# Attention: VectorE's readings of finished pieces ahead of the step's maximum instead of behind it

**Trace summary.** How to read it: one execution, slowest core, us unless ns; L and a number is a source line. 1 busy time by engine, 2 the same in 40 slices (tenths; PEclk the granted TensorE clock), 3 DMA queues, 4 the chain that set the end, 5 groups by cost and what they waited for, 6 DMA issues and landing times. The chain is left out here.

```text
span 2976.7 us, 38007 instructions
## 1 busy us (share of the span) xinstructions
PE 2351.9 (79%) x11549; PEld 1600.6 (54%) x11550; DVE 1554.3 (52%) x2180; ACT 1264.6 (42%) x2058; POOL 1000.8 (34%) x730
## 2 busy tenths in 40 slices
PE   4767676654899992589999989654549999999996
PEld 2222222353899991233333332353349999999996
DVE  6999999733555555267676767343312222222221
ACT  4665654222555450266566665222312233332222
POOL 3789886220000003313122220027213333333332
PEclk7999998755899995799999999755569999999998
DMA  5031120349665544333222231419967777767644
GB/s 201 1 120 50 64 114 0 115 179 352 232 220 199 190 169 124 113 96 94 86 81 90 65 94 38 157 61 365 371 215 200 200 198 180 183 169 199 140 80 104
DMA packets 198075, 439.73 MB, mean 148 GB/s; under 512 B 24790, under 2 KB 62690, under 8 KB 191768
## 3 DMA queue, kind: packets, MB, share of 16 engines
q1 hardware_dynamic: 166104, 367.27, 36.0%
q0 software_dynamic: 31872, 71.26, 11.1%
HBM read 288.46 MB, written 154.09 MB: 149 GB/s over the span
## 5 line engine op out<-in xcount | busy, mean ns | idle before, releaser
L2019 PE MATMUL PS<-W,xh 128*128 x1792 | 456.1, 327 | 18.1 <-SPq L1962 18.1
L1663 DVE TENSOR_REDUCE mx<-PS 128x1 f32<-128x512 f32 x512 | 338.5, 687 | 188.0 <-PE PS L1471 187.7
L361 PE MATMUL PS<-hC,ident 128*128 128x512 f32 x512 | 276.9, 670 | 137.0 <-DVE hC L580 137.0
L1590 ACT ACTIVATE PT<-PS 128x512 f32<-128x512 f32 x512 | 292.3, 596 | 161.9 <-PE PS L1480 158.2
L1978 POOL DMA_INDIRECT Y<-ob,slots x112 | 177.0, 1581 | 461.5 <-ACT ob L2088 353.9
L2019 PEld LDWEIGHTS PS<-W,xh 128*128 128x128 f32 x1792 | 314.2, 188 | 18.5 <-issue 18.5
L254 POOL TENSOR_TENSOR dB<-Bt,du 128x1024 f32<-128x1024 f32 x128 | 300.2, 2360 | 68.2 <-DVE PS L573 66.4
L573 DVE TENSOR_TENSOR_SCAN PS<-PS,dB 128x1024 f32<-128x1024 f32 x128 | 293.8, 2295 | 27.5 <-ACT PS L486 13.2
L2019 PE MATMUL PS<-W,xl 128*128 x896 | 287.6, 321 | 0.0
L361 PEld LDWEIGHTS PS<-hC,ident 128*128 128x128 f32 x512 | 96.2, 205 | 302.4 <-DVE hC L580 223.3
L2088 ACT ACTIVATE ob<-PS,slots 128x512 f32<-128x512 f32 x112 | 77.2, 689 | 414.0 <-DMA Y<-ob,slots 211.5
(11 more groups left out here) (299 smaller groups left out, 4854.4 us busy)
## 6 DMA issues: line engine op xcount, KB each, us to landing
WX<-turnedt SPq DMA_DIRECT2D x16, 4352.0 KB, 15.1
W<-WX SPq DMA_DIRECT2D x272, 256.0 KB
w<-in_L_ffn_w_dram SPq DMA_DIRECT2D x64, 1024.0 KB, 7.3
HK<-parts SPq DMA_DIRECT2D x192, 128.0 KB, 1.8
kqT<-HK SPq DMA_DIRECT2D x128, 192.0 KB
Bt<-BCD SPq DMA_DIRECT2D x16, 1024.0 KB, 6.6
Ct<-BCD SPq DMA_DIRECT2D x16, 1024.0 KB, 4.6
rawdt<-in_L_ffn_w_down_dram SPq DMA_DIRECT2D x16, 704.0 KB, 17.5
```

What stands on the lines that cost most here:

```text
L361: last = pe.matmul(PS[:, YB, :], ident[:, :], hC[:, g % 2, j, :], start=False, stop=(r % CB == CB - 1 and j == NP2 - 1))
L1590: act.activation(a.PT[:, n % PSLOT, t, :], PS[:, 2 + u % 2, :], ACT.Exp, scale=float(HD) ** -0.5).then_inc(s.P, 1)
L1663: dve.tensor_reduce(mx[:, g % 2, t, n % GH:n % GH + 1], PS[:, u % 2, :], AX.X, ALU.max).then_inc(s.mx, 1)
L2019: last = pe.matmul(PS[:, 1 + 2 * (u % 2) + x, 0:F1], a[:, u % 2, c, :], weight(slot, at + (x * DC + c) * F1, F1), start=(c == 0 and n == 0 ...
```

**Starting point.**

| | us |
|---|---|
| median of 3 runs | 2983.89 |
| the profiled execution, its own time | 2978.28 |
| its span in the trace | 2976.7 |
| TensorE matmuls busy in the span | 2351.9 |
| VectorE busy in the span | 1554.3 |
| ScalarE busy in the span | 1264.6 |
| row maxima (line 1663), 512 of them, busy | 338.5 |

**Task.**

```python
q = (x @ Wq).reshape(b, n, N_HEADS, HEAD_DIM)
k, v = jnp.split(ctx @ Wkv, 2, axis=-1)
...
q = apply_axial_rope(q, pos_map)
k = apply_axial_rope(k, ctx_pos_map)
logits = jnp.einsum('bqhd,bkhd->bhqk', q, k) * scale
w = jax.nn.softmax(logits, axis=-1)
attn = jnp.einsum('bhqk,bkhd->bqhd', w, v)
return attn.reshape(b, n, N_HEADS * HEAD_DIM) @ Wout + bout
...
x = x + jnp.tanh(g_xattn[1]) * _L1_xattn_ref(_layernorm(x, axis=-1), ctx_1024, ...)
```

**Change tried.** In VectorE's loop the block with the step's maximum (and, behind the last one of a group, the two copies of `max_parts`) moves from the head of the step to its end, behind the readings. No other engine's program changes.

```diff
         for n in range(FIRST, LAST):
             b, slot = n // NH + 1, n % NH
             for t in range(TB):
-                if 0 <= n + LEAD < HEADS:
-                    maxima(n + LEAD, t)
-                    if (n + LEAD) % GH == GH - 1 and t == TB - 1:
-                        max_parts((n + LEAD) // GH)
                 if n % GH == 2 and t == 0 and 0 <= n // GH - 1 < HEADS // GH:
                     sums_out(n // GH - 1)
                 if n % GH == 3 and t == 1 and 0 <= n // GH - 1 < HEADS // GH:
...
                 for kind, *x in finished(TB * n + t - 1):
                     if kind == "out":
                         residual(x[0], x[1])
+                if 0 <= n + LEAD < HEADS:
+                    maxima(n + LEAD, t)
+                    if (n + LEAD) % GH == GH - 1 and t == TB - 1:
+                        max_parts((n + LEAD) // GH)
```

**Predicted.** TensorE was taken to set the attention stage's pace, with VectorE not full. A gain of 5.5 us less a cost of 3.5 made about 2 us faster: 2982.0 us, range 2974 to 2989.

**Effect.** The kernel needs nearly the same time, 0.32% less.

The changed kernel takes 2971.29 us, the median of 7 runs (2970.24 to 2978.81), against 2983.89 us before; the ratio is 0.9968, with a 95% interval from 0.9959 to 0.9978. That is about 9.5 us faster (0.32% of 2983.89); the two medians lie 12.6 us apart, but the ratio is not that of the medians. Single executions of one kernel lie up to 8.6 us apart here, and up to 13.1 us in the runs further down, and the first traces happen to be of a short execution of the kernel before (2978.28 us) and of the longest of the changed one (2978.81 us, span 2977.2 us), so the two spans can't be set against each other; the rows inside the stage can.

The account below looks back on a forecast made before the run.

Parts of the forecast that it names:

- within 0.2%: Whole kernel: about 2 us faster, a change inside 0.2% either way; chance 0.66.
- The quotient frees the values' piece: TensorE's 6.7 us in 5 waits before writing values into the shared short bank: about 5 to 6 us should go.
- The waits for maxima hardly shrink: TensorE's 15.0 us of waits for maxima hardly shrink, as VectorE's work in the neighbourhood is the same.
- The cost of 3 to 4 us: First-pass matmuls wait for later maxima: about 0.7 us in three batches, less at other residuals, tenths at swaps.
- The strongest way to the other side: VectorE's in-order waits delay maxima 0.3 us in most of 40 steps: about 2992 us; slower by over 0.2%, chance 0.17.

**Why the prediction was right in direction and too small in size.**

The kernel became 9.5 us faster (ratio 0.9968), where 2 us faster and "within 0.2%" had been called likeliest; the median of 2971.29 us lies below the predicted range from 2974 to 2989 us, and 9.5 us below 2983.89 is 2974.4 us, at its lower edge. In what follows, the stretch is that from the attention's first first-pass matmul (one of those whose row maxima VectorE takes) to its last second-pass matmul (one of those whose exponential ScalarE takes), a step is one tile of one head, a slot is a head's place among the 32 of its batch, and "at full clock" leaves out the steps in which TensorE runs at half its clock in one of the two traces compared. The main cause is the quotient of a finished group (VectorE's division of four heads' weighted sums) taken ahead of the step's maximum: with that reading alone moved, the kernel took 2971.09 us and its attention stretch was 7.7 us shorter at full clock, and with everything but that reading moved it took 2982.38 us and the stretch was 0.5 us shorter.

- **The quotient frees the values' piece: right, and a little short in size.** TensorE stood 6.7 us in 5 waits before it could write values into the bank that the quotient reads, and 5 to 6 us of them were to go. They fell to 1.7 us in 2 waits: the step at slot 27 fell from 2.8 to 1.52 us in three batches (0.2 us of that came back in the next step), the one at slot 3 only from 2.98 to 2.38 us in two. That is 4.5 us in sum (3 times 1.11 and 2 times 0.60), with the quotient alone ahead.
- **"The waits for maxima hardly shrink": this step failed.** TensorE's 15.0 us of waits for maxima were to stay, with the reason that VectorE's work in the neighbourhood is the same. The work is, its idle time isn't: where VectorE waits 0.6 us for the first-pass matmul ahead of a maximum, the quotient (0.67 us) now fills that wait and is out of the way when the next readings queue up. At slot 7 the quotient and a residual of 1.43 us had stood behind the same maximum, and TensorE waited 0.67 us for the late maxima, as the kernel before shows (VectorE's rows and TensorE's wait):

```profile
1464.71 0.69 DVE L1663 TENSOR_REDUCE mx<-PS 128x1 f32<-128x512 f32 x1 [0.61 <-PE PS L1471]
...
1465.32 0.25 DVE L1685 RECIPROCAL rden<-PS 128x16 f32<-128x16 f32 x1
...
1465.60 0.42 DVE L1686 TENSOR_TENSOR at<-PS,rden 128x256 f32<-128x256 f32 x1
...
1465.94 0.68 DVE L1707 TENSOR_TENSOR tmp<-PS,bout 128x512 f32<-128x512 f32 x1
...
1466.66 0.75 DVE L1709 SCALAR_TENSOR_TENSOR X<-tmp,tg,X 128x512 f32<-128x512 f32 x1
...
1467.33 2.53 DVE L1663 TENSOR_REDUCE mx<-PS 128x1 f32<-128x512 f32 x4
...
1468.15 0.38 PE L1471 MATMUL PS<-kqT 96*128 96x512 bf16 x1 [0.67 <-DVE mx L1663]
```

With the quotient alone ahead it lies in front of the first of these maxima, and the wait is gone:

```profile
1462.07 0.25 DVE L1685 RECIPROCAL rden<-PS 128x16 f32<-128x16 f32 x1
...
1462.35 0.42 DVE L1686 TENSOR_TENSOR at<-PS,rden 128x256 f32<-128x256 f32 x1
...
1462.76 0.69 DVE L1663 TENSOR_REDUCE mx<-PS 128x1 f32<-128x512 f32 x1
...
1464.75 2.53 DVE L1663 TENSOR_REDUCE mx<-PS 128x1 f32<-128x512 f32 x4
...
1465.58 0.38 PE L1471 MATMUL PS<-kqT 96*128 96x512 bf16 x1
```

These steps fell from 1.27 to 0.64 us, three times 0.62 us, and three steps at slot 15 gained 1.1 us in sum. TensorE's waits for maxima went from 15.0 to 11.4 us.

- **The cost of 3 to 4 us: mis-sized.** It was made up of maxima that come late behind the residual (VectorE's adding of an output row, 1.43 us) and behind products with the cosines that wait for ScalarE's swap (its copy with the halves exchanged). The late maximum after the residual was there: 0.57 us in each of three batches where 0.7 us was forecast, and with the residual alone put back the stretch was 1.5 us shorter than with the whole change, at full clock. But the wait for ScalarE's swap, which did appear (5.2 us in 16 waits of VectorE), cost TensorE little: at slot 0, behind one of these products, one step grew by 0.3 us over the kernel with the quotient alone ahead, and the next shrank by 0.15. And the copy of the sums, which the sum left out, gave 0.3 us in five groups. So all readings but the quotient came out at 0.5 us gained when moved without it, and at 0.7 us lost when moved beside it, not at 3 to 4 us lost.
- **The strongest way to the other side did not come.** It had VectorE hold up maxima in most of some 40 steps with a product or a residual, so that TensorE's waits for maxima double from 15.0 us; they fell to 12.4 us. (Its 2992 us is also about 1 us less than its terms give: 2983.89 less 5.5 plus 15.0 is 2993.4 us.)
- **What lies beyond the order.** TensorE's waits for VectorE fell by 7.6 us, from 21.7 to 14.1, and the steps at full clock by the same 7.6 us in two traces of the changed kernel. That the two agree so closely is in part luck: with the quotient alone, with all but the quotient and with all but the residual ahead they differ by 0.9 to 1.3 us. A second pair of traces, of executions of 2982.28 us before and 2972.78 us after, has 9.5 us between them, of which the stretch gives 8.1: 7.5 us the order at full clock, 0.6 us steps at half clock. The other 1.4 us lie outside the stage, where the two programs are the same, and no run shows that they come from the change; in the first pair of traces (2978.28 and 2978.81 us) what lies outside goes the other way, by 5.8 us. The interval of the ratio, 6.6 to 12.2 us, covers the order's share.

**What to carry to other kernels.**

In an engine that runs in order, ask of each instruction how long the engine would have waited ahead of it: here a reading of 0.67 us placed ahead of an instruction that waited for 0.6 us anyway came earlier and cost next to nothing, while one of 1.43 us that was itself not ready made the maximum behind it late and cost TensorE 0.57 us each time. Move such readings one at a time: one of the five carried the whole gain, and the residual was better left behind the maximum (2969.24 us against 2971.29 and 2973.38 us, a step that only the traces show clearly). Where single executions differ by more than the change, compare the stage step by step between traces, leaving out steps at another clock.

**What the runs showed of the hardware.**

TensorE's clock fell at different places in executions of one kernel that did the same work ahead of the fall. Within the attention stretch half clock took 27.8 us in one trace of the changed kernel and 34.9 us in the other; the extra fall, at slot 28 of the last batch, followed 6 us in which TensorE was busy for 4.92 us in both, at a granted clock of 1.00, and stretched some 20 matmuls from 3.00 to 5.70 us. The Trainium skill, on its page "TensorE: Matmul & The Clock Gate", section "What's actually happening", says that how many matmuls run at the lower clock at a kernel's start varies from run to run of the same kernel; the two traces show such a difference in the middle of a kernel, 34.9 against 27.8 us. In the kernel before, two falls of 3.4 us each in the third batch stood at the same place in both traces, about slots 1 and 3, and neither trace of the changed kernel has them; there the steps were shorter by 0.5 to 0.8 us each, which the full-clock sum leaves out. It leaves out the opposite as well: both traces of the changed kernel fall at slot 2 (6.8 us) and slot 16 (3.4 us) of the last batch, where the kernel before does not, and single steps there were longer by up to 0.8 us.

VectorE's rows show what its order costs: with the residual ahead, it stood 0.39 us for the output piece, and the maximum of a matmul that started at 1482.87 us began only at 1484.47, 1.60 us later and behind both instructions of the residual. Where VectorE stood waiting for such a matmul, the maximum began 0.41 us after the matmul's start (1558.27 to 1558.68 us in the kernel before). The Trainium skill, on the same page, section "Architectural detail: the array is 16× 32×32, not 1× 128×128", states that VectorE's queue is strictly first in, first out; this trace agrees with its 1.60 against 0.41 us.
